# Leaving out four dummy matmuls per unit of attention, from the first keys to the first expert tile

## What was changed

The dummy matmuls of the steps 0 to 61 are left out; those of the steps before 0, and those ahead of the loop, stay.

```diff
                 for n in tiles_at(s, Y_AT):
                     output(n)
-                if s < T_AT[0]:
-                    keep_warm(2 if s < 0 else 4)
+                if s < 0:
+                    keep_warm(2)
```

## The program it belongs to

```python
mod = (_silu(L0_c) @ L0_wmod).reshape(B, 6, 1, -1)
sa, ca, ga, sb, cb, gb = (mod[:, i] for i in range(6))
ga, gb = sign(ga) * maximum(abs(ga), 0.25), sign(gb) * maximum(abs(gb), 0.25)
h = _layernorm(x) * (1 + ca) + sa
# attention: q, k, v = split(h @ w_qkv.T); q, k = rms_norm, rope;
# mask = (q_idx >= k_idx) & (q_idx - k_idx <= 127)
# softmax(where(mask, q k^T / 4, -inf)) @ v, then @ w_o.T
x = x + ga * attn(h)
h = _layernorm(x) * (1 + cb) + sb
# experts: top 2 of h @ Wg.T, w = softmax of the two
# y = sum_e w[e] * (silu(h @ W1[e].T) * (h @ W2[e].T)) @ W3[e].T
x = x + gb * experts(h)
```

## The kernel as it stood

| | |
|---|---|
| median of three runs | 1074.34 us (1064.21 to 1080.52) |
| the profiled execution's own time | 1063.19 us |
| its span in the trace | 1061.4 us |
| mean granted TensorE clock | 0.892 |
| TensorE busy with matmuls | 881.2 us (83%) |
| VectorE, ScalarE, GpSimd busy | 521.6, 443.7, 432.0 us |
| share of TensorE in the chain that ended last | 60% |
| dummy matmuls (line 1278) | 704 records, 102.7 us, 1.7 to 436.0 us |

### Profiler output for the unedited kernel

How to read it: one execution, slowest core, us unless ns; L and a number is a source line. 1 busy time by engine, 2 the same in 40 slices (tenths; PEclk the granted TensorE clock), 3 DMA queues, 4 the chain that set the end, 5 groups by cost and what they waited for, 6 DMA issues and landing times.

```text
span 1061.4 us, 19521 instructions
## 1 busy us (share of the span) xinstructions
PE 881.2 (83%) x5928; PEld 543.6 (51%) x5928; DVE 521.6 (49%) x2043; ACT 443.7 (42%) x1126; POOL 432.0 (41%) x766
## 2 busy tenths in 40 slices
PE   8789989988897887898889888988897497696772
PEld 7455556555654655554455445544554264463541
DVE  2155355455465466446744674457337055335453
ACT  3141444554454453346444644453464243252230
POOL 5310343353256345335633563346238425431221
PEclk9788899999999998989988998898899699697785
DMA  4500038400011001201210112011211323246664
GB/s 134 184 2 21 5 117 259 142 22 31 2 56 61 2 27 56 57 21 47 71 61 22 46 52 62 21 46 51 68 55 61 114 67 107 85 126 221 216 207 170
DMA packets 51174, 84.18 MB, mean 79 GB/s; under 512 B 8626, under 2 KB 33970, under 8 KB 51074
## 3 DMA queue, kind: packets, MB, share of 16 engines
q1 hardware_dynamic: 43874, 63.12, 19.1%
q0 software_dynamic: 7200, 19.82, 5.2%
HBM read 42.84 MB, written 39.81 MB: 78 GB/s over the span
## 4 chain that ended last, share of the span: by engine, by line
PE 60%; issue 13%; DVE 11%; POOL 7%; ACT 5%; another core or an unknown queue 2%; DMA 1%; POOLq 0%; DVEq 0%; SPq 0%; ACTq 0%
PE ps_m L1314 10%; PE ps_s L1335 7%; PE ps_s L1352 7%; PE ps_h L1278 6%; PE ps_o L1363 4%; PE ps_m L1323 3%; PE ps_h L1457 3%; PE ps_m L1391 3%; PE ps_s L1457 3%; PE ps_x L1475 3%; DVE ps_s L976 2%; POOL outputs L692 2%; PE ps_o L1475 2%; PE ps_m L1372 1%
## 5 line engine op out<-in xcount | busy, mean ns | idle before, releaser
L976 DVE CUSTOM_DVE_ANT_0 ps_s<-ps_s,band 128x256 f32<-128x256 f32 (+1 forms) x512 | 191.0, 416 | 267.1 <-PE ps_s L1335 264.9
L617 POOL TENSOR_SCALAR_AFFINE_SELECT probs<-probs 128x512 f32<-128x512 f32 x128 | 84.1, 657 | 274.6 <-ACT probs L814 274.1
L814 ACT ACTIVATE probs<-ps_s 128x512 f32<-128x512 f32 (+1 forms) x256 | 136.9, 542 | 127.2 <-PE ps_s L1352 121.4
L1352 PE MATMUL ps_s<-q_t,k_t 32*128 32x256 f32 (+1 forms) x1024 | 179.1, 426 | 9.4 <-DVE row_max L976 9.0
L1335 PE MATMUL ps_s<-k_t,q_t 32*128 32x256 f32 (+1 forms) x1024 | 175.2, 423 | 9.4 <-ACT k_t L802 8.2
L692 POOL DMA_INDIRECT outputs<-y_tile,tile_to x78 | 77.8, 997 | 136.1 <-ACT y_tile L861 120.5
L1314 PE MATMUL ps_m<-wqkv,h_t 128*128 128x512 f32 (+1 forms) x256 | 108.9, 552 | 19.3 <-DVE weighted L949 9.0
L1352 PEld LDWEIGHTS ps_s<-q_t,k_t 32*128 32x128 f32 x1024 | 87.2, 195 | 42.6 <-issue 19.8
L1335 PEld LDWEIGHTS ps_s<-k_t,q_t 32*128 32x128 f32 x1024 | 83.7, 196 | 45.3 <-issue 24.4
L1278 PEld LDWEIGHTS ps_h<-ident 128*128 128x128 f32 x704 | 95.5, 207 | 21.1 <-issue 19.0
L1278 PE MATMUL ps_h<-ident 128*128 128x128 f32 x704 | 102.7, 294 | 1.7 <-POOLq L585 1.7
(11 more groups left out here) (201 smaller groups left out, 1390.2 us busy)
## 6 DMA issues: line engine op xcount, KB each, us to landing
h_tile<-h_sorted SPq DMA_DIRECT2D x78, 130.0 KB
h_sorted<-empty SPq DMA_DIRECT2D x8, 1040.0 KB, 10.0
x_early<-in_x SPq DMA_DIRECT2D x8, 512.0 KB, 3.8
x_sb<-in_x SPq DMA_DIRECT2D x8, 512.0 KB
resids<-x_sb SPq DMA_DIRECT2D x8, 512.0 KB, 3.2
q_t<-outputs SPq DMA_DIRECT2D x8, 512.0 KB
k_t<-outputs SPq DMA_DIRECT2D x8, 512.0 KB
h_sorted<-empty SPq DMA_DIRECT2D x1, 2990.0 KB, 10.9
```

The source lines that it names most:

```text
L617: pool.affine_select(out=seen[:, :, 0:P], in_=seen[:, :, 0:P], compare_op=ALU.is_ge, fill=0.0, base=0, pattern=[[0, A], [1, P]], channel_m ...
L814: act.activation(probs[:, (UNITS * row + unit) % PROBS, two, 0:nq], ps_s[:, :].rearrange("p (a c) -> p a c", a=A)[:, two, 0:nq], ACT.Exp). ...
L976: ins = dve.tensor_tensor_reduce(score[a][:, 0:nk], score[a][:, 0:nk], band[:, 2 * P - nk:2 * P], 1.0, -3e38, ALU.add, ALU.max, row_max[:, ...
L1352: pe.matmul(score[a][:, 0:nq], k_t[row % 2][at, g, j * P:(j + 1) * P], q_t[row % 2][at, g, j * P:j * P + nq], start=True, stop=True).then_ ...
```

## Measured

Change in run time: +2.5%.

The changed kernel takes 1087.46 us (median of ten runs, 1079.36 to 1108.04) against 1070.88 us for ten runs of the kernel before; these medians differ by 1.5%. Of the ten runs of each, six of the kernel before and one of the changed kernel were in a slow state, over 1.5% above the fastest run of their kernel, and the ratio of the others is 1.0248, 95% interval 1.0193 to 1.0304. It is slower, clear of noise; whether by more than 2% the interval leaves just open.

What follows compares the result with a forecast made beforehand. TensorE was taken to bound the stretch with the dummies: 62 units at 4.6 us full clock and 8.3 us half clock (30%) make 330 us against some 335, a gain of 5 us; forecast 1069 us, from 1045 to 1102 us.

Steps and rivals of the forecast that it cites:

- the forecast's sum: Stretch of 62 units: 285 us without dummies at full clock; with 30% at half clock 330 us against some 335, gain 5 us.
- TensorE sets the pace where the dummies stood: Between 340 and 362 us the four dummies of a unit lie on TensorE's path, the next score matmuls right behind them.
- the dummies cost 0.89 us a step: Removing the four dummies takes 0.89 us off each of 62 units on TensorE, 55 us at most.
- its 5.2 us a unit: Time of an attention unit with dummies at clock 0.97, from probs-times-V counts in 220 to 340 us.
- 0.35 us a step: Part of each 0.89 us that becomes waiting for score banks freed by VectorE's maxima and ScalarE's exponentials.
- the clock would fall to 0.85 or 0.86: TensorE's clock in the stretch without dummies, down from 0.97; 30% of the time at half clock.
- the way to the other side: Without dummies half-clock spells take half of the stretch, its units being thinner than those of 500 to 560 us; 1106 us.
- a sum over the two levels of the clock: 62 units at 4.6 us at full clock and 8.3 us at half clock, shares 0.7 and 0.3: 330 us.
- the rest of the program only moves as a whole: Outside the stretch that had the dummies, the program only shifts in time.
- The strongest rival: In the steps 0 to 61 dummies only space matmuls so banks are free; the clock follows TensorE's stops. No chance given.

## Afterwards

### Why the prediction was wrong

The main cause: without the dummies TensorE's granted clock from the first key scores to the first expert tile fell from 0.96 to 0.77, and the unchanged matmuls of that stretch were busy 299.8 us instead of 225.4 us. That costs 74.4 us, more than the 70.7 us of dummies that were saved, and 18.2 us of the saving became waits. The stretch grew from 333.9 to 355.8 us; in two more traces of the changed kernel it took 355.8 and 359.0 us. The kernel took 1.0248 times the time before (1.0193 to 1.0304). The longer records are the clock's: in both kernels a score matmul of 256 columns took 423 to 426 ns wholly at full clock and 691 to 710 ns wholly at half clock, and 21 of them ran wholly at half clock before, 261 after.

The prediction was 1069 us, no change to speak of, from 1045 to 1102 us. The measured 1087.46 us lies inside the range, but the kernel became slower, clear of noise, where the forecast's sum gave a gain of 5 us. Slower by over 2%, where the ratio points, had a chance of 0.32; within 2% had 0.46. Step by step:

- That TensorE sets the pace where the dummies stood, and that they lie on its path: right. With eight dummies a step instead of four, 53.5 us more of them made the stretch 34.4 us longer, after the clock (0.99) and fewer waits had given back 19.1 us.
- That the dummies cost 0.89 us a step, 55 us at most: too small. They were busy for 70.7 us, 1.14 us a step. The sum nevertheless set 285 us for the 62 units against some 335 us, a saving of 50 us, where 0.89 less 0.35 us on 62 steps is 33 us; its 5.2 us a unit make 322 us, not 335. That 50 us is near the measured saving, 70.7 less 18.2 or 52.5 us, is luck.
- That 0.35 us a step, 21.7 us for 62 steps, of the dummies' time would turn into waits for score banks: the size was right (18.2 us), the releaser only in part. 10.3 us of new waits are for ScalarE's copy of the keys, which is no score bank, and 7.1 us for its exponentials; waits for VectorE's maxima grew only from 2.9 to 3.7 us.
- That the clock would fall to 0.85 or 0.86: this is the step that failed. It was 0.77, 0.77 and 0.76 in three traces. The prediction took 0.89 from a stretch with expert tiles and went a little below it. The guess for no dummies is about the clock that two dummies a step held, 0.87. That half of the stretch without dummies could stand at half clock was written down there, but only as the way to the other side, and that is nearly what came.
- That the stretch is a sum over the two levels of the clock, with 4.6 us for a unit of attention at full and 8.3 us at half clock, 62 units: it fits. A mean of 0.77 is 46% of the time at half clock, and 62 / (0.54/4.6 + 0.46/8.3) = 359 us, against 355.8 and 359.0 us in the traces. The forecast put 30% into the same formula and got 330 us. So the mechanism was right, and the term that made the forecast miss is the share of time at half clock: 30% where 46% was measured. The 8.3 us came from no row, and no run shows the two unit times apart: the score matmuls of 256 columns took 1.6 to 1.7 times as long at half clock, where 8.3 is 1.8 times 4.6.
- That the rest of the program only moves as a whole: nearly. The work behind the first expert tile took 621.9 us before and 625.7 to 631.9 us in the three traces of the changed kernel, but also 629.8 us with two dummies a step and 631.1 us with eight.

The strongest rival was that the dummies merely spaced out TensorE's work. It fell: with twelve matmuls of one element in place of the four dummies, idle time was back to 36.6 us (37.8 us before the change), but the clock was 0.80 and the kernel still took 1.0247 times the time before. With dummies in the first 31 of the 62 steps only, the first half ran as before (151.8 against 154.4 us, clock 0.98) and the second lost 19.7 us at a clock of 0.73: the loss sits where the dummies are missing. That run's ratio, 1.0293 (1.0201 to 1.0384), is as large as that of the full change and more than its trace shows, which is of the fastest of four executions (1077.02 to 1096.90 us); how the loss divides between the halves stays open.

The 9.1 us that the first trace of the changed kernel is longer ahead of the first keys don't come with the change each time. All eight traces have the same instructions there. Two of the three traces of the changed kernel took 114.7 and 114.8 us at a clock of 0.73, and the third 99.1 us at 0.93; the others took from 94.2 us at 0.98 to 105.7 us at 0.85. What sets the clock's course there wasn't tried.

The Trainium skill, on its page "TensorE: Matmul & The Clock Gate", section "A second HAM failure mode: psum-queue depth-cycling", tells of a kernel that cycles through PSUM banks and pauses so often between groups of matmuls that the clock swings between its two levels. The traces here agree on the swing: in the changed kernel stretches of 8 us stand at 1.00 with 55 matmul records and at 0.50 with 41. They add that pauses are not all of it, since twelve matmuls of one element a step brought the idle time back to 36.6 us and the clock stayed at 0.80.

### What to carry to other kernels

A dummy matmul on the path can still be worth its time, and its account has two sides that the trace gives: its own busy time and what the unchanged matmuls gain at the clock it holds (here 70.7 us against 74.4 us, and 18.2 us of waits that it hides). When dummies are to go, don't borrow the clock from another stage; leave out half of them, or those of half the steps, and read the clock there. The amount has an optimum: of none, two, four and eight a step, four was the fastest here, and with eight the kernel took 1.0309 times the time of four, about as much as with none.

### What the runs showed of the hardware that was not expected

The clock fell after short pauses. In the run with dummies in the steps 0 to 30 only, these are the microseconds 255 to 262 (busy time, records, granted clock), a little behind the last dummy at 252.6 us:

```profile
255.00:256.00 1.00, 0.90 (x12) 1.00 0.00 0
256.00:257.00 1.00, 0.31 (x5) 1.00 0.07 16
257.00:258.00 1.00, 1.00 (x17) 1.00 0.00 0
258.00:259.00 1.00, 0.55 (x6) 1.00 0.00 0
259.00:260.00 1.00, 1.00 (x11) 1.00 0.01 2
260.00:261.00 1.00, 1.00 (x12) 0.97 0.02 4
261.00:262.00 1.00, 1.00 (x6) 0.50 0.01 2
```

And TensorE's work there, in order of time:

```profile
256.79 0.38 PE L1335 MATMUL ps_s<-k_t,q_t 32*128 32x128 f32 x2 [0.69 <-ACT k_t L802]
...
258.52 1.92 PE L1407 MATMUL ps_m<-wg,h_t 128*128 128x8 f32 x16 [0.45 <-ACT max_rows L808]
```

The two pauses ahead of the fall at 261 us were 0.69 and 0.45 us long. Between them TensorE was busy with scores of 32 rows, probabilities times V and a transpose, and behind them with the router's matmuls of 8 columns. A longer pause of 1.01 us, which ended at 249.67 us while dummies still ran, was followed by no fall: the clock stood at 1.00 up to 260 us. Whether the pauses or the work between them brought the fall, no run shows.

Matmuls of one element didn't hold the clock either (0.80 with 45.6 us of them, 0.96 with 70.7 us of full ones). And from the first keys to the first expert tile the changed kernel's TensorE was busy 84% of the time at a clock of 0.77, while the kernel before, from its first expert tile at 439.5 to 846.2 us, was busy 84% at 0.89. So a TensorE that the profile shows as busy need not be one that keeps its clock.
